# A fused state-space block with layer norm and residual: the order of GpSimd's transfers, the slots of the second chunk's tiles, and the place of the W_ffn stores

**Trace summary.** One profiled execution on the slowest core, in us unless ns is written; L12 is line 12 of the kernel. 1 busy time (PEld: TensorE's weight loads), 2 busy tenths in 40 slices (PEclk: granted clock), 3 DMA queues, 4 the chain that ended last, 5 costly groups with the idle time before them and its releaser, 6 DMA issues.

```text
span 1360.4 us, 16370 instructions; the slowest of 8 cores (1347.5 to 1360.4 us)
## 1 busy us (share of the span) xinstructions
PE 1198.8 (88%) x4392; PEld 470.9 (35%) x4392; DVE 1307.1 (96%) x626; ACT 1199.0 (88%) x1924; POOL 142.6 (10%) x163
## 2 busy tenths in 40 slices
PE   5787977889899998989998998999989899987887
PEld 3332432333333333333333333333333343333332
DVE  5799999999999999999999999999999999989897
ACT  3799998999999998999999999999988888877771
POOL 1011110000110110011011001101101110112010
PEclk9767776788787887788877887787878788877777
DMA  9546677346555566654665475575666437566442
GB/s 282 83 104 144 140 139 186 91 123 163 126 114 144 117 145 138 146 114 119 160 128 127 122 162 121 117 146 116 125 142 115 89 87 178 86 167 122 99 93 70
DMA packets 126249, 176.45 MB, mean 130 GB/s; under 512 B 31232, under 2 KB 87104, under 8 KB 126160
## 3 DMA queue, kind: packets, MB, share of 16 engines
q1 hardware_dynamic: 112480, 150.49, 40.6%
q0 software_dynamic: 13680, 24.91, 17.7%
HBM read 101.45 MB, written 35.65 MB: 101 GB/s over the span
## 4 chain that ended last, share of the span: by engine, by line
DVE 28%; issue 28%; PE 20%; DMA 14%; ACT 8%; DVEq 1%; SPq 0%; ACTq 0%
DVE h L763 22%; DMA u<-u 13%; PE pS L522 5%; ACT da L955 4%; PE pB L488 3%; PE pR L508 2%; DVE pS L775 2%; PE pX L533 2%; PE pX L536 2%; DVE yb L791 1%; DVE u L834 1%; PE pO L533 1%; PE pO L536 1%; DMA xnT<-xn 1%; PE pX L454 1%
## 5 line engine op out<-in xcount | busy, mean ns | idle before, releaser
L763 DVE TENSOR_TENSOR_SCAN h<-da,u 128x4112 f16<-128x4112 f16 (+1 forms) x134 | 1115.7, 8329 | 15.5 <-DMA u<-u 14.0
L955 ACT ACTIVATE da<-dl,consb 128x512 f16<-128x512 f16 x1024 | 640.2, 708 | 1.4 <-DVE dl L769 0.7
L522 PE MATMUL pS<-h,eye 128*128 128x512 f16 x1024 | 315.8, 464 | 118.8 <-DVE yb L791 103.0
L522 PEld LDWEIGHTS pS<-h,eye 128*128 128x128 f16 x1024 | 110.8, 112 | 305.6 <-issue 305.3
L406 POOL TENSOR_TENSOR u<-dl,xin 128x512 f16<-128x512 f16 x62 | 71.0, 1145 | 1083.1 <-DVE h L763 1083.1
L488 PE MATMUL pB<-xin,wx 128*128 128x512 f16 x512 | 152.0, 451 | 0.6 <-DVE Bf L820 0.6
L498 PE MATMUL pC<-xin,wx 128*128 128x512 f16 x512 | 148.9, 444 | 0.0
L508 PE MATMUL pR<-xnT,win 128*128 128x512 f16 x512 | 146.4, 438 | 0.0
L454 PE MATMUL pO<-xnT,win 128*128 128x512 f16 x344 | 97.6, 436 | 0.3
L533 PE MATMUL pX<-xnT,wo 128*128 128x512 f16 x304 | 86.4, 436 | 0.0
L536 PE MATMUL pX<-yb,wo 128*128 128x512 f16 x304 | 86.4, 437 | 0.0
(11 more groups left out here) (149 smaller groups left out, 979.1 us busy)
## 6 DMA issues: line engine op xcount, KB each, us to landing
u<-u SPq DMA_DIRECT2D x62, 896.0 KB, 7.1
wo<-wos SPq DMA_DIRECT2D x56, 512.0 KB, 9.1
xtile<-x SPq DMA_DIRECT2D x48, 512.0 KB, 7.2
yt<-xt SPq DMA_DIRECT2D x56, 256.0 KB, 8.7
yt<-ost POOLq DMA_DIRECT2D x56, 256.0 KB, 5.3
wx<-w_x POOLq DMA_DIRECT2D x15, 256.0 KB, 6.8
xnT<-x SPq DMA_DIRECT2D x4, 512.0 KB, 6.9
da<-w_in SPq DMA_DIRECT2D x4, 512.0 KB, 12.3
```

The costliest lines, as they stand in the source:

```text
L522: mm = te.matmul(pS[s % 2][:, :], eye[:, :], h[:, n * SEG + 2:(n + 1) * SEG], start=(n == 0), stop=(n == NST - 1))
L763: v.tensor_tensor_scan(h[:, n0 * SEG:n1 * SEG], da[:, n0 * SEG:n1 * SEG], u[p][:, 0:(n1 - n0) * SEG], 0.0, op0=ALU.mult, op1=ALU.add).then ...
L955: sc.activation(da[:, n * SEG + 2:(n + 1) * SEG], dl[s % 2][:, :], AF.Exp, scale=cc(C_AL + k * NST + n)).then_inc(act_da, 1)
```

**Starting point.**

| | before |
|---|---|
| median of 3 runs | 1357.87 us (1356.55 to 1359.91) |
| the profiled execution: its time, its span | 1361.89 us, 1360.4 us |
| VectorE (DVE) busy | 1307.1 us, 96% |
| ScalarE (ACT) busy | 1199.0 us, 88% |
| TensorE (PE) busy | 1198.8 us, 88% |
| GpSimd (POOL) busy | 142.6 us, 10% |
| the 134 scans | 1115.7 us busy, 15.5 us idle before them |

**Task.**

```python
xn = layernorm(x)
xr = xn @ in_proj_w.T + in_proj_b
x_in, res = silu(xr[..., :1024]), xr[..., 1024:]
ssm = x_in @ x_proj_w.T + x_proj_b            # 16 + 1024 + 1024 columns
delta = clip(softplus(ssm[..., :16] @ dt_proj_w.T + dt_proj_b), 1e-5, 0.1)
Bm, Cm = ssm[..., 16:1040], ssm[..., 1040:]
A = clip(-exp(A_log), -5.0, -0.01)            # 1024 features x 16 states
# for each position t, for every feature and each of its 16 states
h = clip(h * clip(exp(A * dt), 1e-6, 1.0) + B_t * dt * x_t, -100, 100)
y = sum(h, states) * C_t + D_param * x_t
attn = y * silu(res) @ out_proj_w.T + out_proj_b
# a complex product: W_real and W_imag are unfolded from small factors
ffn = concat([xr_ @ Wr.T - xi_ @ Wi.T + br, xr_ @ Wi.T + xi_ @ Wr.T + bi])  # xr_, xi_ = halves of xn
return x + attn + ffn
```

**Change tried.** In three places, work is put in another order; none is added or left out.

- On GpSimd, in every slot, the issues of `residual` and `accumulate` stand ahead of the product of `step_x`, no longer behind it.
- In `schedule()`, the eight x_in tiles of the second chunk are computed in slots 1, 3, 4 and 5 (two in each) in place of 1, 2, 3 and 4; the eight W_ffn units go 1, 1, 3, 3 to slots 4, 5, 6 and 7 in place of 2, 2, 2, 2.
- On SyncE, in slot 7, the W_ffn stores with their wait stand behind the input-to-output copy and the transpose, no longer ahead of them.

```diff
@@ schedule()
             for m in range(8):
-                xin_at[1 + m // 2] += [(1, m)]
+                xin_at[(1, 3, 4, 5)[m // 2]] += [(1, m)]
...
     for i in range(8):
-        wf_at[4 + i // 2] += [(0, i)]
+        wf_at[(4, 5, 6, 6, 6, 7, 7, 7)[i]] += [(0, i)]
@@ SyncE
-                if s == 7:
-                    sy.wait_ge(act_w, 16)
-                    for i in range(2):
-                        sy.dma_start(
-                            out=bass.AP(wos_d, i * 4 * 128 * 2 * D + D, [[2 * D, 128], [128 * 2 * D, 4], [1, D]]),
-                            in_=bass.AP(wf16[i], 0, [[DCH * TC, 128], [D, 4], [1, D]])).then_inc(d_wff, 16)
                 if s < NOUT:
...
                 for (c, t) in ap_at[s]:
                     transpose(c, t)
+                if s == 7:
+                    sy.wait_ge(act_w, 16)
+                    for i in range(2):
+                        sy.dma_start(
...
@@ GpSimd
             for s in range(0, NSL):
+                for (c, m) in pre_at[s - 1]:
+                    residual(m)
+                for (c, m) in out_at[s - 1]:
+                    accumulate(c, m)
                 if 1 <= s < NSL - 1:
                     step_x(s + 1)
-                for (c, m) in out_at[s - 1]:
-                    accumulate(c, m)
-                for (c, m) in pre_at[s - 1]:
-                    residual(m)
```

More of the change, by code:

```diff
@@ L332, in _ @@
                     transpose(c, t)
+                if s == 7:
+                    sy.wait_ge(act_w, 16)
+                    for i in range(2):
+                        sy.dma_start(
+                            out=bass.AP(wos_d, i * 4 * 128 * 2 * D + D, [[2 * D, 128], [128 * 2 * D, 4], [1, D]]),
+                            in_=bass.AP(wf16[i], 0, [[DCH * TC, 128], [D, 4], [1, D]])).then_inc(d_wff, 16)
                 for q, (_, _, _, su) in enumerate(x_uses):
```

**Estimate beforehand.** VectorE, busy for 96% of the span, was taken to bound the kernel, so only its gaps could be won. 1357.9 us less 9 late and 4 early gave about 1345 us, with a range of 1339 to 1354 us.

**Outcome.** The kernel now needs 1.1% less time.

The changed kernel takes 1342.62 us (median of 4 runs, 1342.16 to 1346.5) against 1358.66 us before (median of 4, 1356.55 to 1359.91). The ratio is 0.989, with a 95% interval of 0.9867 to 0.9913: 1.1% faster, 16 us.

A forecast was written before the change was run, and what follows sets the result against it.

The forecast's parts named there:

- VectorE bounds the kernel and only its gaps can be won: Whole kernel: VectorE is busy 96% of the span, its work unchanged, so only its few gaps can be won.
- The transfers beside the copy make it late: Late slots: GpSimd's accumulation and two residual transfers, issued just ahead of u's copy, precede a 3.14 us scan wait.
- The moved issues will start some microseconds before the product: GpSimd, late: moved transfers start before the product, the output tile being long evacuated, and land by the copy's start.
- the 5 us held back for TensorE: Late: rest of the 14.0 us beyond 9 stays; weight loads run beside the copy and TensorE has little slack.
- Nine of the 14.0 us late, since TensorE would become the next limit: Late, 7 slots: 9 of 14.0 us of scan waits for u's copy won; TensorE may become the next limit.
- Four of the 5.8 us early: Early: 4 of 5.8 us of VectorE's waits before the clip of dl won, by moved tiles and earlier transpose.
- the 1.8 us allowed: Slots 6 and 7: a W_ffn unit more each on nearly full ScalarE, so only 4 of 5.8 us counted.

**Why the prediction was right, and where it was not.**

The forecast was 1345 us within 1339 to 1354, by 9 us won late, in VectorE's waits for the copy of u (the 896 KB transfer that the next slot's first scan reads), and 4 us early, in its waits for dl; measured were 1342.62 us, 16 us less than before.

**The main cause.** The 16 us come mostly from taking GpSimd's accumulation transfers away from the copy of u: with that move alone the kernel took 1345.18 us against 1356.79 (ratio 0.9905, 0.9888 to 0.9923), and VectorE's wait for the copy fell from 8.2 to 14.4 us on the eight cores to 0.2 to 1.3 us. The early part alone, without GpSimd's new order, took 1352.8 us (ratio 0.9962, 0.9947 to 0.9977). The two gains, 11.6 and 4.0 us, make up the 16 us, and neither kernel had the changed kernel's higher clock in its profile: TensorE's granted clock was 0.81 on the slowest core of each, against 0.91. The accumulations alone had not made the copy late: with the eight residual transfers left out instead, and the accumulations where they had been, a single run took 1342.41 us, and only one core had any wait for the copy (2.1 us).

**VectorE bounds the kernel and only its gaps can be won.** Right. Its busy time was 1307.1 us before and 1306.9 us after.

**The transfers beside the copy make it late.** Right as a mechanism. With accumulation and two residuals beside it the copy took 11.2 us (median of the four slots), with two residuals 9.0 us, with the accumulation alone 7.2 us, with both issued well ahead of it 6.9 us. VectorE waits only for what lies above the slack, the about 8.65 us from the copy's issue to the next slot's first scan where there is no gap.

**"The moved issues will start some microseconds before the product ... and should have landed when the copy starts."** This step failed for the residual transfers. It held for the accumulations, which wait for their output tile in the middle of a slot. The residuals stood first in the loop and were ready, so GpSimd issued them right behind the product of the slot before, 1.2 us ahead of the copy (0.6 us before the change). Moving them alone gave a ratio of 0.9992 (0.997 to 1.0014). That the number held in spite of it is in part luck. With the accumulation gone, the two residuals brought the copy only just past the slack (9.0 us against 8.65), and 2.8 us of wait were left in the changed kernel; and the 5 us held back for TensorE were not needed. With accumulations ahead of residuals, and both ahead of the product, no core waited and the kernel took 1340.38 us.

**Nine of the 14.0 us late, since TensorE would become the next limit.** Mis-sized: 11.2 us were won on the profiled core. TensorE did not take over. In the run with the accumulations moved alone, at a granted clock of 0.81, only 1.0 us of waits for the copy were left and the waits for TensorE's sums stayed at 4.3 us.

**Four of the 5.8 us early.** The early part alone bears the 4.0 us out. On the profiled core the waits for dl fell by only 2.2 us, with 0.6 us of another gap; but that core had the smallest wait in slot 8 of all eight (3.2 us; the others 3.6 to 4.9), and over the cores the early part alone took the middle of these waits from 6.7 to 3.4 us. The gains were as forecast: slot 3's 2.2 us went with ScalarE's table change and two Silus in slot 2, and slot 8's 3.2 us went with the transpose ahead of the stores, which was shown by that move alone: no core waited for dl there. The price was higher than the 1.8 us allowed: 1.77 and 1.21 us of new waits in slots 6 and 7, each of which got a third W_ffn unit. A third W_ffn unit in a slot needs a PSUM bank that the first has just used, and ScalarE stood idle for 1.31 us waiting for TensorE, besides its own added work.

**The profiled spans differ by more than the times** (19.7 us against 16). 2.3 us of it lie before the second slot, where nothing was changed, and 2.6 us in the wait for TensorE's sums at the end. The latter goes with the granted clock: in the 10 us up to that wait it was 0.81 before and 1.00 in the changed kernel, where the wait was 1.7 us; with the accumulations moved alone, at 0.81 there, the wait was 4.3 us as before. Neither was counted as the change's.

**What to carry to other kernels.**

When a transfer is waited for late in a run but not in the steady part, list what other transfers are issued within a few microseconds of it, and compare its landing time with its slack in both places: a neighbour costs nothing until the slack is used up, and then each microsecond counts. Moving an issue up in a loop does not move it in time by itself: GpSimd ran its instructions in their order here, each as soon as its waits were met, so a ready transfer at the head of a loop starts right behind the last instruction of the turn before. To keep it clear of something, put it behind a wait that ends at the right moment.

**What the runs showed of the hardware that was not expected.**

The granted TensorE clock of the profiled runs was 0.782 of 2.4 GHz on core 2 before the change and 0.909 after it, with the same 4392 matmuls (1198.8 and 1057.7 us busy). The time hardly follows it: of the changed kernel's four runs, one with 0.901 to 0.911 on the cores took 1342.24 us, one with 0.841 to 0.896 took 1342.16 us, one with 0.833 to 0.912 took 1343.01 us, and only the one with the lowest clock, 0.818 to 0.907, took more, 1346.5 us. The kernel with accumulations, then residuals ahead of the product took 1340.22 to 1340.56 us at 0.81 to 0.92. Why the clock rose is open; no run was made for it. The profiled runs of the kernels with parts of the change or with its blocks swapped had 0.80 to 0.87.

A product of GpSimd right behind its own residual issues is recorded with 1.54 us where one that starts alone takes 1.15 us. It cost nothing here: in the run with it no core's VectorE waits for GpSimd behind such a product.
